# An earlier finishing chain and earlier expert tasks beside a selective scan on one Trainium2 core

## The chip, the cores and the metric

The kernel runs on one core of one Trainium2 chip. A core has TensorE (PE: matmul; its weight loads are listed apart as PEld), VectorE (DVE), ScalarE (ACT), GpSimd (POOL) and SyncE (SP, which only issues transfers here), each with an instruction queue of its own that runs in order, and DMA engines. Engines meet through semaphores. The metric is the device time of one launch in microseconds (us), the median of several runs.

## What is computed

Four batch elements, each with 256 positions and 256 channels. First a selective state-space block (Mamba) over a context, gated by the normalised input; then a layer norm and a mixture of 8 experts of which the best 2 are averaged.

```python
u = silu(conv(in_proj(ctx)))                    # per element: 256 channels x 256 positions
delta, B, C = softplus(dt_proj(dt_lo)), ...     # from x_proj(u); 16 states per channel
state = state * exp(delta * A) + (delta * u) * B    # scan over the 256 positions
y = (state * C).sum(states) + D * u
x = x + tanh(g_xattn) * y * silu(layernorm(x))
h = layernorm(x)
top2 = top_k(h @ gate_w + gate_b, 2)
x = x + tanh(g_ffn) * mean over top2 of relu(h @ expert_w[e] + expert_b[e])
```

All eight experts are computed for every position, and a mask of zeros and ones picks two.

## The kernel before, in words

Channel and state together make 4096 rows per element. They are worked in 32 steps (`STEPS`), 8 per element (`SB`), and each step in two banks of 128 x 512 (`NU`), 64 banks in all. A bank's number is what the change's few words call a unit; element b's own scan fills banks 16b to 16b+15. For bank m:

- TensorE spreads delta*u and delta over the rows (`spread_unit(m)`, L966: one matmul into `du_ps`, one into `delta_ps`). It runs two banks ahead: at bank k it issues the spread of k+2, which waits for the scan of k-1 to give its buffer back (L982).
- ScalarE makes `da = exp(delta*A)` (`exp_delta`, L572, also two ahead).
- VectorE multiplies by B one bank ahead (`make_dbu(m+1)`, L768, at bank m), then scans (`scan(m)`, L777).
- GpSimd multiplies a finished step by C (`scale_states(i)`, L530, 128 x 1024), in order with its other work.
- TensorE sums the 16 states into `y_ps` (`sum_states`, L989, 8 matmuls, with 2 more of D*u where a half of an element begins). At step i it sums step i-3 (`SUM_LAG`), in the last element step i-2 (`SUM_LAG_LAST`); `sums_at` (L110) says which.

When an element's last step is summed its finishing chain starts: `gate` (VectorE), `yt` (TensorE transposes), `residual` (VectorE: x1 and its statistics), four small GpSimd instructions for the norm, `normalize` (ScalarE), `xt` (TensorE transposes, ScalarE copies), `logits` (TensorE), `choose` (VectorE: best two; then the masks, on GpSimd for elements 0 and 1 in `choose_mask`, on VectorE for 2 and 3). Then 16 expert tasks (2 position tiles x 8 experts): three groups of matmuls on TensorE (L1040, L1042) and one masked relu on ScalarE (L672); GpSimd adds the relus of a tile (`fold`, `add`, `sum`), VectorE adds them onto x1 (`finish`, L851), SP stores.

Two hand-made tables place all this while the next element scans. `schedule()` puts the chain's parts at offsets from the next element's first bank (`FINISH`, and `FINISH_2` for element 2) and the experts from `UNITS_FROM` on, 16 tasks over 13 banks (for element 2 from `UNITS_FROM_2`). `PREPARE` puts the preparation of elements 2 and 3 (projections `dt_lo`, `b_rep`, `c_rep`, `dt0`, `dt1`, then softplus and the split into three parts that are sent through DRAM for the spread) at negative offsets from their own first bank. Element 3's preparation so falls, for TensorE, on banks 22 to 26. Each engine walks the table bank by bank; GpSimd walks it by steps, scale first, then the step's tasks. What does not fit ahead of bank 64 goes to the tail: element 3's own chain, with left expert tasks of element 2 between its parts (`AHEAD`), and then element 3's 16 expert tasks.

TensorE's projections, transposes, logits and expert results share two PSUM slots (`work`, `open_slot` L331), in the order of the table: a task waits until the task two before it has been read out.

Of the kernel before, what the change touches and what calls it, by code (L numbers as in the profile page):

```python
# [26 lines left out]
NB = 4  # L27
# [12 lines left out]
SB = H * NK  # L40
# [19 lines left out]
SUM_LAG = 3  # L60
SUM_LAG_LAST = 2
# [22 lines left out]

Z_BANK = 3

FINISH = (("gate", 4), ("yt", 5), ("residual", 6), ("normalize", 8), ("xt", 9), ("logits", 10), ("choose", 11))
FINISH_2 = (("gate", 3), ("yt", 4), ("residual", 5), ("normalize", 7), ("xt", 8), ("logits", 9), ("choose", 10))
UNITS_FROM = 14
UNITS_IN = 13  # L90
UNITS_FROM_2 = 11
UNITS_IN_2 = 13
FINISH_LAG = 4

# [3 lines left out]
def bank_of(b, unit):  # L98

    if b == NB - 2:  # L100
        return NU * SB * (b + 1) + UNITS_FROM_2 + unit * UNITS_IN_2 // UNITS
    return NU * SB * (b + 1) + UNITS_FROM + unit * UNITS_IN // UNITS


def finish_of(b, tile):

    return (bank_of(b, tile * NE + NE - 1) + FINISH_LAG + 1) // NU * NU


def sums_at(i):  # L110

    def until(step):
        return step - (SUM_LAG if step < (NB - 1) * SB else SUM_LAG_LAST) + 1

    return range(max(until(i - 1), 0), max(until(i), 0))


def summed_late(b, tile):

    return finish_of(b, tile) >= NU * STEPS  # L120


def extra(b, unit):

    tile, e = divmod(unit, NE)
    late = summed_late(b, tile)
    if late:
        return {NE // 2 - 1: [("fold_late", b, tile)], NE - 1: [("combine", b, tile)]}.get(e, [])
    return {NE // 2 - 1: [("fold", b, tile)], NE - 3: [("add", b, tile)], NE - 1: [("sum", b, tile)]}.get(e, [])


def schedule():


    banks = NU * SB
    last = NB * banks
    at = [[] for _ in range(last + 1)]
    at[Z_BANK].append(("z_gates", None))
    for b in range(1, NB):
        for name, bank in PREPARE_1 if b == 1 else PREPARE:  # L140
            at[(0 if b == 1 else banks * b) + bank].append((name, b))
    left, sums = [], []
    for b in range(NB - 1):
        for name, bank in FINISH_2 if b == NB - 2 else FINISH:
            at[banks * (b + 1) + bank].append((name, b))
        for unit in range(UNITS):
            bank = bank_of(b, unit)
            if bank < last:
                at[bank].append(("expert", b, unit))
                if summed_late(b, unit // NE):  # L150
                    sums += extra(b, unit)
                else:
                    at[bank] += extra(b, unit)
            else:
                left += [("expert", b, unit)] + extra(b, unit)
        for tile in range(NT):
            if not summed_late(b, tile):
                at[finish_of(b, tile)].append(("finish", b, tile))

    b = NB - 1  # L160
    tail = at[last]
    tail.append(("gate", b))
    for name, ahead in AHEAD:
        count = 0
        while count < ahead:
            count += left[0][0] == "expert"
            tail.append(left.pop(0))
        tail.append((name, b))
        if name == "residual":
            tail += [sums.pop(0), ("normalize", b)] if sums else [("normalize", b)]  # L170
        if name == "xt":
            tail += sums
    tail += left
    for unit in range(UNITS):
        tail += [("expert", b, unit)] + extra(b, unit)
    return at


SCHEDULE = schedule()


def flamingo_block(nc, ctxt, inpt, xpt, dtwt, vecs, ident_in, pick_in, gather_in, direct_in, x_in, ew_in, eb_in, out):
    es = ExitStack()
    with es:
        def sb(name, shape, dt=F32):
            return es.enter_context(nc.sbuf_tensor(name, shape, dt))
# [71 lines left out]
        logits = sb("logits", [P, NT, NE])  # L258
# [45 lines left out]
        def v(name, i=None):  # L304
            s = vec[:, COLS[name]]
            return s if i is None else s[:, i:i + 1]
# [9 lines left out]
        for task in all_tasks:  # L316
            kind, b = task[0], task[1]
# [105 lines left out]
        def _(pool):  # L423
# [42 lines left out]
            def scale_and_bias(b):  # L466

                if b == NB - 1:
                    pool.wait_ge(x1_last, 1)
                    nc.gpsimd.tensor_tensor(rstd2[:, b, :], var_eps2[:, b, :], v("power")[:, 0:NT],  # L470
                                            ALU.pow).then_inc(x1_rstd, 1)
                    return
                pool.wait_ge(x1_moments, b + 1)
                nc.gpsimd.tensor_scalar(var_eps2[:, b, :], moments2[:, b, :, 1], EPS, 1.0, ALU.add,
                                        ALU.mult).then_inc(x1_var, 1)
                pool.wait_ge(x1_var, b + 1)
                nc.gpsimd.tensor_tensor(rstd2[:, b, :], var_eps2[:, b, :], v("power")[:, 0:NT],
                                        ALU.pow).then_inc(x1_rstd, 1)
                pool.wait_ge(x1_rstd, b + 1)
                nc.gpsimd.tensor_tensor(mean_rstd2[:, b, :], moments2[:, b, :, 0], rstd2[:, b, :],  # L480
                                        ALU.mult).then_inc(x1_mean, 1)
                pool.wait_ge(x1_mean, b + 1)
                nc.gpsimd.tensor_scalar(bias2[:, b, :], mean_rstd2[:, b, :], -1.0, 1.0, ALU.mult,
                                        ALU.mult).then_inc(x1_bias, 1)

            def choose_mask(b):

                if b >= NB - 2:
                    return
                pool.wait_ge(top_found, b + 1)  # L490
                nc.gpsimd.tensor_copy(top_f[:], top_at[:, :, 0:2]).then_inc(top_cast, 1)
                pool.wait_ge(top_cast, b + 1)
                for m, place in ((mask0, 0), (mask1, 1)):
                    for t in range(NT):
                        nc.gpsimd.tensor_scalar(m[:, t, :], v("iota"), top_f[:, t, place:place + 1], None,
                                                ALU.is_equal).then_inc(top_matched, 1)
                pool.wait_ge(top_matched, 2 * NT * (b + 1))
                nc.gpsimd.tensor_tensor(mask[:, b], mask0[:], mask1[:], ALU.add).then_inc(masks_done, 1)
# [17 lines left out]
            def sum_experts(b, t):  # L516

                tile = b * NT + t
                for e in (NE - 2, NE - 1):
# [5 lines left out]
                nc.gpsimd.tensor_tensor(relu_of(b, t, 0, 1), relu_of(b, t, 0, 1), relu_of(b, t, 1, 2),  # L525
                                        ALU.add).then_inc(experts_summed, 1)

            run = {"rest": rest, "low": low, "choose": choose_mask, "fold": fold,
                   "add": add_experts, "sum": sum_experts}
            def scale_states(i):  # L530
                b = i // SB
                pool.wait_ge(scanned, NU * (i + 1))
                c_wide = c_rep[:, b % 3, :].rearrange("p (a l) -> p a l", a=1).broadcast_to([P, NJ, L])
                strips = state[:, i % RING, :].rearrange("p (j l) -> p j l", j=NJ)
                nc.gpsimd.tensor_tensor(strips, strips, c_wide,  # L535
                                        ALU.mult).then_inc(scaled, 1)
# [4 lines left out]
            for i in range(STEPS):  # L541

                for task in SCHEDULE[NU * i] + SCHEDULE[NU * i + 1]:
                    if task[0] == "residual":
                        scale_and_bias(task[1])
                if i < STEPS - 1:
                    scale_states(i)
                for task in SCHEDULE[NU * i] + SCHEDULE[NU * i + 1]:
                    if task[0] in run:
                        run[task[0]](*task[1:])  # L550
# [579 lines left out]
```

## Time and profile before

| | |
|---|---|
| median of 3 runs | 213.6 us (211.93 to 214.93) |
| profiled execution, its own time | 214.09 us |
| its span, first to last instruction | 212.3 us |
| mean granted TensorE clock | 0.876 of full speed |
| busy: PE, DVE, ACT, POOL | 177.6, 174.8, 124.9, 121.0 us |
| start of the first scan (bank 0) | 27.79 us |
| end of the scan of bank 63 | 178.43 us |
| last matmul of the experts issued | from 207.70 us on |

A clock of 1.00 is TensorE's upper level, 2.4 GHz, and 0.50 its lower, 1.2 GHz. Busy time is an average over stages that differ; what counts below is which engine waits for which at a given bank.

### The profile page before, as it was taken

How to read it: one execution, taken by the hardware profiler on the slowest of the kernel's cores; microseconds unless marked ns; L12 is line 12 of the kernel's file. 1: busy time of each engine (PE TensorE's matmuls, PEld its weight loads, DVE VectorE, ACT ScalarE, POOL GpSimd, SP SyncE). 2: the span in 40 equal slices, each digit the busy share in tenths (PEclk: the TensorE clock that was granted, in tenths of full speed). 3: DMA queues.
4: the chain of work that ended last, by engine and by line, in shares of the span. 5: the costliest groups of instructions: out<-in, count | busy, mean ns of one | idle time of the engine just before them, and what ended most of it. 6: DMA issues, size and time to landing. Idle time of an engine off the chain costs nothing.

```text
span 212.3 us, 2992 instructions
## 1 busy us (share of the span) xinstructions
PE 177.6 (84%) x990; PEld 103.3 (49%) x990; DVE 174.8 (82%) x286; ACT 124.9 (59%) x278; POOL 121.0 (57%) x95
## 2 busy tenths in 40 slices
PE   7769999129827898887899998599999997889993
PEld 6238875013302122442556655155665754668872
DVE  0598289987999999969998999969899998694424
ACT  2537477996951762776568486545659652334442
POOL 0043226748690976996099999998968683200000
PEclk9976999757975555995999999789999999999998
DMA  6900033771340103050010303200000000000000
GB/s 201 324 1 3 25 99 88 193 293 52 99 133 15 49 0 102 0 148 0 3 52 0 100 0 99 77 25 0 0 3 25 2 2 28 0 25 25 0 28 25
DMA packets 17215, 12.43 MB, mean 59 GB/s; under 512 B 1736, under 2 KB 16560, under 8 KB 17072
## 3 DMA queue, kind: packets, MB, share of 16 engines
q1 hardware_dynamic: 15872, 11.14, 17.7%
q10 hardware_dynamic: 1328, 1.10, 1.6%
q8 instruction: 8, 0.13, 0.2%
q14 instruction: 7, 0.06, 0.1%
HBM read 8.03 MB, written 4.19 MB: 58 GB/s over the span
## 4 chain that ended last, share of the span: by engine, by line
PE 50%; DVE 17%; issue 12%; ACT 10%; POOL 8%; DMA 2%; POOLq 1%; SPq 0%; DVEq 0%; ACTq 0%
PE work L1042 16%; PE work L943 6%; PE y_ps L1001 5%; DVE state L784 5%; POOL state L535 5%; DVE du_ps L775 4%; PE du_ps L959 3%; PE delta_ps L959 3%; PE delta_ps L927 3%; PE work L1040 3%; ACT da L580 3%; ACT gate_z L593 2%; PE du_ps L962 2%; PE delta_ps L962 2%; PE y_ps L999 2%
## 5 line engine op out<-in xcount | busy, mean ns | idle before, releaser
L535 POOL TENSOR_TENSOR state<-state,c_rep 128x1024 f32<-128x1024 f32 x31 | 73.0, 2359 | 25.6 <-DVE state L784 25.4
L784 DVE TENSOR_TENSOR_SCAN state<-da,du_ps 128x512 f32<-128x512 f32 x64 | 77.3, 1208 | 0.8 <-ACT da L580 0.8
L580 ACT ACTIVATE da<-delta_ps,a_neg 128x256 f32<-128x256 f32 x128 | 53.1, 472 | 25.1 <-PE delta_ps L959 20.8
L1042 PE MATMUL work<-ew,xnt 128*128 128x256 f32 x256 | 64.3, 380 | 0.0
L672 ACT ACTIVATE relus<-work,mask 128x256 f32<-128x256 f32 x64 | 30.3, 473 | 40.4 <-PE work L1042 38.9
L775 DVE TENSOR_TENSOR du_ps<-du_ps,b_rep 128x512 f32<-128x512 f32 x64 | 43.5, 680 | 8.8 <-PE du_ps L959 4.0
L1042 PEld LDWEIGHTS work<-ew,xnt 128*128 128x128 f32 x256 | 44.1, 193 | 8.4
L959 PE MATMUL du_ps<-stack,spread 96*128 96x512 bf16 x60 | 25.8, 430 | 19.4 <-DVE state L784 14.9
L959 PE MATMUL delta_ps<-stack,spread 96*128 96x512 bf16 x60 | 26.0, 433 | 1.3 <-ACT da L580 1.3
L1001 PE MATMUL y_ps<-state,gather 128*32 128x256 f32 x256 | 24.2, 459 | 1.2 <-DVE state L916 1.2
L959 PEld LDWEIGHTS du_ps<-stack,spread 96*128 96x128 bf16 x60 | 6.2, 103 | 35.5 <-DVE state L784 17.2
L1040 PE MATMUL work<-eb_rows,ones 128*128 128x256 bf16 x64 | 17.8, 279 | 0.0
L943 PE MATMUL work<-u,w_xp 128*128 128x256 f32 (+1 forms) x48 | 15.4, 454 | 2.7 <-ACT u L586 2.7
L1001 PEld LDWEIGHTS y_ps<-state,gather 128*32 128x32 f32 x256 | 5.5, 117 | 16.5 <-issue 14.6
L943 PEld LDWEIGHTS work<-u,w_xp 128*128 128x128 f32 (+1 forms) x48 | 7.8, 175 | 9.7 <-issue 8.3
L453 POOL TENSOR_TENSOR vals_rest<-vals,parts 128x1024 f32<-128x1024 f32 (+1 forms) x5 | 8.7, 1736 | 6.6 <-ACT parts L636 6.6
L1040 PEld LDWEIGHTS work<-eb_rows,ones 128*128 128x128 bf16 x64 | 6.3, 98 | 10.5 <-issue 7.4
L463 POOL TENSOR_TENSOR parts<-vals_rest,parts 128x1024 bf16<-128x1024 f32 (+1 forms) x5 | 8.7, 1742 | 4.3 <-ACT parts L643 4.3
L927 PE MATMUL delta_ps<-ones 128*128 128x128 bf16 x110 | 9.6, 268 | 1.0 <-POOL ones L424 1.0
L738 DVE SCALAR_TENSOR_TENSOR conv<-delta_ps,vec,conv 128x510 f32<-128x510 f32 (+2 forms) x6 | 4.1, 741 | 7.4 <-ACT conv L569 7.3
L927 PEld LDWEIGHTS delta_ps<-ones 128*128 128x128 bf16 x110 | 9.1, 124 | 1.8 <-POOL ones L424 1.0
L959 PEld LDWEIGHTS delta_ps<-stack,spread 96*128 96x128 bf16 x60 | 6.1, 102 | 5.2 <-ACT da L580 2.1
(98 smaller groups left out, 201.8 us busy)
## 6 DMA issues: line engine op xcount, KB each, us to landing
turn<-parts SPq DMA_DIRECT2D x9, 256.0 KB, 2.6
stack<-turn SPq DMA_DIRECT2D x18, 128.0 KB, 2.9
ew<-ew_in SPq DMA_DIRECT2D x1, 2048.0 KB, 8.2
xs<-x_in ACTq DMA_DIRECT2D x1, 1024.0 KB, 8.4
out<-x SPq DMA_DIRECT2D x8, 128.0 KB, 1.7
turn<-parts SPq DMA_DIRECT2D x6, 128.0 KB, 1.9
stack<-turn SPq DMA_DIRECT2D x12, 64.0 KB, 2.1
ctx<-ctxt SPq DMA_DIRECT2D x2, 256.0 KB, 4.7
```

The costliest lines, as they stand in the source:

```text
L453: nc.gpsimd.tensor_tensor(vals_rest[:, :, hs], vals[:, :, hs], parts[:, b % 2, 0, :, hs], ALU.subtract).then_inc(rest_done, 1)
L535: nc.gpsimd.tensor_tensor(strips, strips, c_wide, ALU.mult).then_inc(scaled, 1)
L580: ins = nc.scalar.activation(da[:, m % DA_RING, cols], delta_ps[:, m % 2, cols], ACT.Exp, scale=a_neg[:, at:at + 1])
L672: nc.scalar.activation(relus[:, tile % 2, e * DI:(e + 1) * DI], ps, ACT.Relu, scale=mask[:, b, unit // NE, e:e + 1]).then_inc(free_of("exp ...
L775: nc.vector.tensor_tensor(bank, bank, b_wide, ALU.mult).then_inc(dbu_done, 1)
L784: nc.vector.tensor_tensor_scan(state[:, m // NU % RING, cols], da[:, m % DA_RING, :], du_ps[:, m % DU_RING, :], 0.0, ALU.mult, ALU.add).th ...
L927: nc.tensor.matmul(delta_ps[:, 0, 0:P], ones[:], ones[:], start=True, stop=True)
L943: ins = nc.tensor.matmul(ps[0:cols.stop - cols.start, :], w_xp[:, h, cols], u[:, b, h, :], start=(h == 0), stop=(h == H - 1))
L959: return nc.tensor.matmul(bank, spread[:, k, :], stack[:, b % 2, which, strips, :], start=True, stop=True)
L1001: ins = nc.tensor.matmul(y_ps[j * STRIP:(j + 1) * STRIP, h, :], gather[:, k, :], state[:, i % RING, j * L:(j + 1) * L], start=False, stop= ...
L1040: nc.tensor.matmul(ps, ones[:], eb_rows[:, cols], start=True, stop=False)
L1042: ins = nc.tensor.matmul(ps, xnt[:, b, t, k, :], ew[:, k, cols], start=False, stop=(k == 1))
```

## The change

The chain's offsets move from 4..11 (element 2: 3..10) to 2..8 for all three elements, with `logits` and `choose` in one bank. The experts of elements 0 and 1 start at offset 10 in place of 14, those of element 2 at 9 in place of 11. So that the gate can stand at offset 2, the last step of each element is summed at the next element's second step, with the step before it, two steps behind in place of three. Within a bank the chain's parts are put ahead of everything else (a stable sort). GpSimd makes the masks of a step ahead of that step's multiplication by C, not after it.

```diff
-FINISH = (("gate", 4), ("yt", 5), ("residual", 6), ("normalize", 8), ("xt", 9), ("logits", 10), ("choose", 11))
-FINISH_2 = (("gate", 3), ("yt", 4), ("residual", 5), ("normalize", 7), ("xt", 8), ("logits", 9), ("choose", 10))
-UNITS_FROM = 14
+FINISH = (("gate", 2), ("yt", 3), ("residual", 4), ("normalize", 6), ("xt", 7), ("logits", 8), ("choose", 8))
+UNITS_FROM = 10
 UNITS_IN = 13
-UNITS_FROM_2 = 11
+UNITS_FROM_2 = 9
@@ sums_at
-        return step - (SUM_LAG if step < (NB - 1) * SB else SUM_LAG_LAST) + 1
+        early = step >= (NB - 1) * SB or (step - SUM_LAG_LAST + 1) % SB == 0
+        return step - (SUM_LAG_LAST if early else SUM_LAG) + 1
@@ schedule
-        for name, bank in FINISH_2 if b == NB - 2 else FINISH:
+        for name, bank in FINISH:
+    for tasks in at[:last]:
+        tasks.sort(key=lambda task: task[0] not in chain)
@@ gpsimd
-            run = {"rest": rest, "low": low, "choose": choose_mask, "fold": fold,
+            run = {"rest": rest, "low": low, "fold": fold,
@@ gpsimd, ahead of scale_states(i)
+                    if task[0] == "choose":
+                        choose_mask(task[1])
```

## Rows read from the trace of the kernel before

**Rows 1.** Windows: stretch, length, busy us (count) of PE, PEld, DVE, ACT, POOL, clock.

```profile
80.50:83.00 2.50, 2.46 (x12) 1.14 (x13) 2.50 (x5) 0.84 (x2) 2.35 (x1) 0.50 0.50 127
85.00:90.00 5.00, 4.34 (x25) 2.24 (x23) 5.00 (x7) 3.85 (x10) 4.69 (x4) 1.00 0.00 0
...
164.00:178.40 14.40, 14.38 (x96) 9.16 (x94) 14.23 (x24) 8.28 (x20) 10.20 (x6) 1.00 0.02 7
...
188.00:208.60 20.60, 20.60 (x108) 16.36 (x107) 10.14 (x28) 9.47 (x20) 0.00 (x0) 1.00 0.06 20
```

**Rows 2.** Timeline of TensorE in the tail (start, us): two expert tasks in sequence.

```profile
206.62 0.27 PE L1040 MATMUL work<-eb_rows,ones 128*128 128x256 bf16 x1
...
207.59 0.27 PE L1040 MATMUL work<-eb_rows,ones 128*128 128x256 bf16 x1
```

**Rows 3.** Timeline of VectorE: gate, residual and choice of element 0.

```profile
78.07 0.69 DVE L792 TENSOR_TENSOR ctx<-y_ps,gate_z 128x512 f32<-128x512 f32 x1 [0.47 <-PE y_ps L1001]
78.68 0.69 DVE L775 TENSOR_TENSOR du_ps<-du_ps,b_rep 128x512 f32<-128x512 f32 x1
...
82.11 0.85 DVE L797 SCALAR_TENSOR_TENSOR x<-work,tanh_g,xs 128x256 f32<-128x256 f32 x2
...
83.82 0.67 DVE L775 TENSOR_TENSOR du_ps<-du_ps,b_rep 128x512 f32<-128x512 f32 x1
...
85.53 0.67 DVE L775 TENSOR_TENSOR du_ps<-du_ps,b_rep 128x512 f32<-128x512 f32 x1
...
94.10 0.18 DVE L825 TENSOR_TENSOR logits<-work,vec 128x16 f32<-128x16 f32 x1 [1.64 <-PE work L1028]
```

**Rows 4.** Timeline of TensorE beside that chain.

```profile
73.50 1.08 PE L1001 MATMUL y_ps<-state,gather 128*32 128x256 f32 x8
74.51 0.61 PE L959 MATMUL du_ps<-stack,spread 96*128 96x512 bf16 x1
...
80.54 0.61 PE L959 MATMUL du_ps<-stack,spread 96*128 96x512 bf16 x1 [0.61 <-DVE state L784]
...
84.88 0.39 PE L959 MATMUL du_ps<-stack,spread 96*128 96x512 bf16 x1
...
85.33 1.03 PE L943 MATMUL work<-u,w_xp 128*128 128x256 f32 x4
86.19 0.38 PE L959 MATMUL du_ps<-stack,spread 96*128 96x512 bf16 x1
...
89.46 0.93 PE L1018 MATMUL work<-ident,xn 128*128 128x128 f32 x4 [0.61 <-ACT xn L654]
...
90.75 0.64 PE L1001 MATMUL y_ps<-state,gather 128*32 128x256 f32 x8
91.32 1.13 PE L950 MATMUL work<-dt_lo,w_dt 8*128 8x256 f32 x4
93.03 1.03 PE L1028 MATMUL work<-vec,xnt 128*128 128x8 f32 x8 [0.59 <-ACT sp_relu L617]
```

**Rows 5.** Timeline of VectorE: the longest later wait, two finishes, a fix-up.

```profile
38.73 2.71 DVE L753 TENSOR_TENSOR sp_fix<-sp_exp,sp_rest 128x512 f32<-128x512 f32 x1
...
137.54 0.46 DVE L854 SCALAR_TENSOR_TENSOR x<-relus,half_tanh,x 128x256 f32<-128x256 f32 x1
...
141.42 0.70 DVE L775 TENSOR_TENSOR du_ps<-du_ps,b_rep 128x512 f32<-128x512 f32 x1 [1.69 <-PE du_ps L959]
...
175.29 2.01 DVE L854 SCALAR_TENSOR_TENSOR x<-relus,half_tanh,x 128x256 f32<-128x256 f32 x1
```

**Rows 6.** Timeline of GpSimd: products with C, a fold, the split.

```profile
36.07 4.83 POOL L535 TENSOR_TENSOR state<-state,c_rep 128x1024 f32<-128x1024 f32 x2
...
112.73 1.27 POOL L504 TENSOR_TENSOR relus<-relus 128x512 f32<-128x512 f32 x1
...
127.44 2.13 POOL L463 TENSOR_TENSOR parts<-vals_rest,parts 128x1024 bf16<-128x1024 f32 x1
...
174.67 2.35 POOL L535 TENSOR_TENSOR state<-state,c_rep 128x1024 f32<-128x1024 f32 x1
```

More of the change, by code:

```diff
@@ L141, in schedule @@
             at[(0 if b == 1 else banks * b) + bank].append((name, b))
-    left, sums = [], []
+    left, sums, chain = [], [], [name for name, _ in FINISH]
     for b in range(NB - 1):
-        for name, bank in FINISH_2 if b == NB - 2 else FINISH:
+        for name, bank in FINISH:
             at[banks * (b + 1) + bank].append((name, b))
```

## The prediction

> **What bounds the kernel now.** I read the windows by stage first, then VectorE's timeline from scan to scan, then TensorE's and GpSimd's beside it, and the waits last. In the tail the windows show TensorE at 20.60 of 20.60 us at clock 1.00 [rows 1]: one expert task after another, 207.59 - 206.62 = 0.97 us each [rows 2], 25 of them from bank 64 on. In the loop VectorE sets the pace: a bank costs it 85.53 - 83.82 = 1.71 us [rows 3], and it leaves this pace only for its other tasks (gate 0.61, residual 1.71, choice 0.77) and where it waits. After bank 16 it waits 6.1 us in all: 2.1 in element 0's chain (0.47 at the gate, 1.64 at the choice [rows 3]), 4.0 behind, of which 1.69 in one place [rows 5]. All these are waits for TensorE. Its clock is 0.50 just behind the first gate and 1.00 later [rows 1], and in the last stretch of the loop both engines are full, 14.38 and 14.23 of 14.40 us [rows 1]. So TensorE is late in bursts, and a task moved to another bank counts by what TensorE has in that bank.
>
> **The tail.** Nine expert tasks of element 2 were left for it; starting at bank 57 in place of 59, seven are. 2 x 0.97 = 1.95 us go. What must cover element 3's choice still does: three left tasks and its first expert, 4 x 0.97 = 3.9 us, against a choice that begins up to 0.7 us later, as one fold of relus (0.69) now stands ahead of it on VectorE; it had nearly 2 us to spare. Bounds: -1.95, or 0 if that cover failed.
>
> **The gate of element 0 (bank 18).** Two sums now stand ahead of the gate where one did. A sum takes 74.51 - 73.50 = 1.01 us at this clock [rows 4], so the wait of 0.47 becomes 1.5: +1.0. (At the upper clock a sum is 91.32 - 90.75 = 0.57: +0.5 at the least.) The gate starts at 78.07 - 2 x 1.71 + 1.01 = 75.66.
>
> **The wait ahead of bank 24's scan.** After the gate (0.61) VectorE does scans 19 and 20, the residual (82.11 to 83.82: 1.71) and scan 21, to 83.11. TensorE's bank 22 can start only then (some 0.1 later, at 83.25) and holds what it held before: a spread, the D*u pair, a sum and element 3's dt_lo, 84.88 - 80.54 = 4.34 us, nearly all at 0.50 [rows 1, 4]. Before, the residual stood in this bank on VectorE and covered it; now it stands two banks earlier. The spread for bank 25 starts at 83.25 + 4.34 = 87.6 and its product with B can begin 0.4 later, 88.0; VectorE is there at 83.11 + 2 x 1.71 = 86.5. +1.5; 0 if the clock were at its upper level by then, +2.0 if it rises later than in this row. I take the row.
>
> **The choice (bank 24).** Its logits stand in the same bank. From 87.6 TensorE has a spread (84.88 to 85.33: 0.45), the transposes xt (0.93 busy, some 0.8 before the next can follow), a wait of about 0.65 because b_rep's slot is read out by ScalarE only after an exp, b_rep (85.33 to 86.19: 0.86), a spread (0.53), a sum (0.57) and the logits (93.03 to 94.10: 1.07) [rows 3, 4]: 4.9 us, to 92.5. VectorE, held to 88.0, has scanned by 89.7 and waits 2.8, where it waited 1.64: +1.1 (+0.5 at least, if bank 22 is short).
>
> **Two preparations and two experts in one bank (26).** dt0 and dt1 fill both PSUM slots; the next task got its slot 93.03 - 91.32 = 1.71 us after dt0 began [rows 4], waiting for ScalarE. The next tasks are now the first two experts, 1.95 us. Spread 0.53, sum 0.57, 1.71 and 1.95: the spread for bank 29 starts 4.9 us after scan 25, its product can begin at 5.3; VectorE is there after 2 x 1.71 = 3.4. +1.9; +1.1 if the slots cost nothing, +2.9 if the pause ahead of bank 26 puts the clock down. No such burst was there before. In all, element 0's chain: +5.5, bounds +2.1 and +7.2.
>
> **Elements 1 and 2 (from bank 31 on).** Worked in the same way from bank to bank at the upper clock, the waits come to 0.2 (gate 1), 1.0 (choice 1: logits in its own bank behind a sum), 2.25 in banks 42 to 51, where experts fill TensorE and VectorE has little else, 0.35 (gate 2) and 0.6 (choice 2): 4.4 against 4.0. The four finishes took 0.46 to 2.01 [rows 5], 4.15 above four short ones: they are long when GpSimd is in a product (175.29 to 177.30, beside one from 174.67 to 177.02 [rows 6]). Laid beside GpSimd's new order they exceed by 1.1, 0.8, 0.1 and 0.4: -1.7. In all -1.3; bounds -5 (no wait, no long finish) and +2.
>
> A rule of the Trainium skill bears on this ("SBUF — State Buffer", "SBUF: two separate sides"): VectorE and GpSimd share a port pair that is held for a whole instruction, and the other blocks. By it the fold that moves beside element 3's delta would hold one of that task's instructions up to 1.27 us longer, and the sum would be 1.3 us higher; the row of the fix-up below leans the same way.
>
> **Costed at nothing.** The masks of element 1 wait on GpSimd behind a sum and the last split, 2.13 us [rows 6], and so come about 2 to 4 us after scan 41; ScalarE, which waits for them, has its exp for bank 44 done by then and needs the next at about 6. The last split is also 2 us later against the scans; its way through DRAM (a transfer out and one back, medians of 2.6 and 2.9 us in the page's list of issues) ends within a microsecond of when TensorE needs it at bank 46. If that cover fails: up to +1.5. The earlier sums ask GpSimd for the product two banks sooner; it is done within 2.4 us of the scan, and 3.4 us are given. The stores are behind no one.
>
> **Sum:** -1.95 + 5.5 - 1.3 = +2.25 us. On the profiled execution, 214.09 us (a span of 212.3 and 1.8 around it, 0.5 above the median): 216.3; on the median of 213.6: **215.9 us**, 1% slower.
>
> **The rivals.**
> - Faster. Element 3's scan (banks 48 to 63) is set by TensorE, which is at 14.38 of 14.40 us [rows 1]. It loses 3 of 20 expert tasks there, 2.9 us, and 2 in the tail; if the bursts of bank 22 to 26 hid too, the time is 213.6 - 4.9 = 208.7. Against it: VectorE is at 14.23 of the same 14.40. It decides if VectorE's own work there is under TensorE's new sum.
> - No difference but the tail. The waits only change places, and 213.6 - 1.95 = 211.7. For it: 0.47 and 1.64 go as well, and TensorE has the same tasks in all. Against it: bank 26.
> - Slower. The clock stays at 0.50 through banks 22 to 26, every term there at its upper end: +7.2 - 1.3 - 1.95 = +4, and a late split 1.5 more: 219.1. It decides if the clock is not at 1.00 by about 88 us.
> - GpSimd beside delta. A fix-up instruction took 2.71 us beside two products of GpSimd [rows 5, 6], where its like takes 0.69; the first fold now falls on element 3's delta at bank 30. The fold takes 1.27 [rows 6]: +1.3, 217.2.
>
> **How the numbers follow.** The likeliest case, bursts that cost about what the rows say, has 0.46; the tail alone 0.20; the lower clock 0.16; GpSimd beside delta 0.08; the faster case 0.10. A measurement of this kernel can tell about 2% from no change (209.3 to 217.9). Faster by more: the faster case, little else: 0.09. Slower by more: most of the clock case, a part of GpSimd's and the upper end of the likeliest: 0.24. Within 2%: 0.67. The range takes in the tail case (211.7) and the clock case (219.1) and leaves the faster one out: 210.8 to 219.4. The likeliest case's own range is 213.5 to 218.
>
> **What would show it.** In the profile after: 23 expert tasks of 0.97 from bank 64 on, in place of 25; VectorE waiting about 1.5 us ahead of the first gate, 1.5 at the product for bank 25, 2.8 at the first choice and 1.9 at the product for bank 29; element 3's delta starting some 5 us later than its 100.0 us; waits of about 4 us from there to the last gate, so the last gate some 4 us later than 180.5. I am wrong if the first experts at bank 26 leave VectorE without a wait, if the clock is up before bank 22, or if the scans of banks 48 to 63 take several microseconds less.

## The result and the profile after

| | before | after |
|---|---|---|
| median of 4 runs | 213.35 us (211.93 to 214.93) | 220.98 us (220.82 to 221.44) |
| profiled execution, its span | 214.09, 212.3 us | 221.44, 219.7 us |
| VectorE: scan 0 to scan 15 | 40.1 us | 40.2 us |
| scan 15 to scan 31 (element 0 is finished) | 36.9 us | 45.5 us |
| scan 31 to scan 63 (elements 1 and 2) | 72.5 us | 73.2 us |
| scan 63 to the end (the tail) | 35.1 us | 34.2 us |

The ratio is 1.038, with an interval of 1.032 to 1.044: slower. Ratios leave out executions that the chip itself disturbed, medians are over all of them, and the profiled executions of e2, e4 and e9 below were such ones, so that of theirs only large differences are read. The stages are worked out from the starts of these scans in VectorE's timeline. Scan 0 starts at 27.79 us before and 26.60 after; this start, which the change doesn't touch, lay anywhere from 24.1 to 28.3 us in the kernels below, so stages say more than ends. All of the loss, 8.6 us, lies in one stage, in which element 0 is finished.

VectorE's timeline of the kernel after shows its waits (start, duration, line, operation; in brackets the idle time before it and what released it). They answer to [rows 3, 5].

```profile
74.50 0.69 DVE L797 TENSOR_TENSOR ctx<-y_ps,gate_z 128x512 f32<-128x512 f32 x1 [1.31 <-PE y_ps L1006]
...
87.27 0.70 DVE L780 TENSOR_TENSOR du_ps<-du_ps,b_rep 128x512 f32<-128x512 f32 x1 [1.81 <-PE du_ps L964]
...
91.98 0.17 DVE L830 TENSOR_TENSOR logits<-work,vec 128x16 f32<-128x16 f32 x1 [2.90 <-PE work L1033]
...
101.48 0.70 DVE L780 TENSOR_TENSOR du_ps<-du_ps,b_rep 128x512 f32<-128x512 f32 x1 [3.51 <-PE du_ps L964]
...
107.76 1.64 DVE L758 TENSOR_TENSOR sp_fix<-sp_exp,sp_rest 128x512 f32<-128x512 f32 x1
...
120.38 0.69 DVE L797 TENSOR_TENSOR ctx<-y_ps,gate_z 128x512 f32<-128x512 f32 x1 [1.32 <-PE y_ps L1006]
...
134.99 0.18 DVE L830 TENSOR_TENSOR logits<-work,vec 128x16 f32<-128x16 f32 x1 [0.72 <-PE work L1033]
...
142.73 0.70 DVE L780 TENSOR_TENSOR du_ps<-du_ps,b_rep 128x512 f32<-128x512 f32 x1 [1.36 <-PE du_ps L964]
...
151.13 0.70 DVE L780 TENSOR_TENSOR du_ps<-du_ps,b_rep 128x512 f32<-128x512 f32 x1 [1.38 <-PE du_ps L964]
...
172.15 0.17 DVE L830 TENSOR_TENSOR logits<-work,vec 128x16 f32<-128x16 f32 x1 [1.08 <-PE work L1033]
```

The first four are element 0's gate, the product for bank 25 (ahead of bank 24's scan), the choice and the product for bank 29: 9.53 us of waiting, where the stage had 2.11 before [rows 3]. With the fix-up, 1.64 in place of the 0.69 that it took at this place before, that is 7.4 + 0.95 = 8.4 of the 8.6 us.

The largest wait, 3.51 us, is TensorE's bank 26. TensorE's timeline of the kernel after:

```profile
94.61 0.39 PE L964 MATMUL du_ps<-stack,spread 96*128 96x512 bf16 x1 [1.26 <-DVE state L789]
94.84 0.38 PE L964 MATMUL delta_ps<-stack,spread 96*128 96x512 bf16 x1
95.14 0.64 PE L1006 MATMUL y_ps<-state,gather 128*32 128x256 f32 x8
95.72 1.12 PE L955 MATMUL work<-dt_lo,w_dt 8*128 8x256 f32 x4
97.43 0.27 PE L1045 MATMUL work<-eb_rows,ones 128*128 128x256 bf16 x1 [0.59 <-ACT sp_relu L622]
97.54 1.87 PE L1047 MATMUL work<-ew,xnt 128*128 128x256 f32 x4
99.20 0.42 PE L1045 MATMUL work<-eb_rows,ones 128*128 128x256 bf16 x1
99.41 1.81 PE L1047 MATMUL work<-ew,xnt 128*128 128x256 f32 x4
101.06 0.38 PE L964 MATMUL du_ps<-stack,spread 96*128 96x512 bf16 x1
```

The windows of the kernel after give the clock (stretch, length, busy us and count of PE, PEld, DVE, ACT, POOL, clock, DMA share, GB/s):

```profile
80.00:86.00 6.00, 3.90 (x15) 1.56 (x16) 5.42 (x9) 2.40 (x6) 4.10 (x6) 0.50 0.33 87
86.00:88.00 2.00, 2.00 (x8) 0.72 (x6) 0.73 (x2) 0.78 (x3) 2.00 (x2) 0.67 0.00 0
88.00:96.00 8.00, 5.88 (x39) 3.36 (x40) 5.03 (x12) 4.12 (x12) 4.88 (x8) 1.00 0.37 100
...
98.00:100.00 2.00, 2.00 (x7) 1.46 (x6) 0.00 (x0) 0.49 (x2) 1.95 (x1) 0.50 0.00 0
...
102.00:104.00 2.00, 2.00 (x16) 0.97 (x16) 2.00 (x4) 1.86 (x6) 0.00 (x0) 1.00 0.00 0
...
116.00:118.00 2.00, 2.00 (x6) 1.05 (x6) 1.69 (x3) 0.81 (x2) 2.00 (x2) 0.50 0.00 0
```

TensorE comes to bank 26 after 1.26 us without work, stands 0.59 more for a PSUM slot, and has its clock fall from 1.00 to 0.50 just as the two experts begin: they take 99.20 - 97.43 = 1.77 and 101.06 - 99.20 = 1.86 us where two in the tail take 0.97 each [rows 2]. VectorE does nothing from 98 to 100. The clock falls a second time by 116, behind element 3's delta, during which TensorE idles 2.54 us. The kernel before had a low clock at nearly the same time, but only spreads and sums lay in it. Its windows there:

```profile
95.00:101.00 6.00, 4.47 (x22) 1.21 (x21) 6.00 (x7) 3.94 (x10) 3.92 (x7) 0.50 0.00 0
```

VectorE is busy for 6.00 of these 6.00 us: there the low clock made it wait for nothing.

### The profile page after: what moved, and what is told of

It is laid out like the page before. It is cut to its first block, busy times and chain, and to the rows that moved or that the text cites. A ratio compares the mean times of both kernels' runs of the same rounds, so it can differ in the third digit from the quotient of the medians.

```text
span 219.7 us, 2992 instructions
## 1 busy us (share of the span) xinstructions
PE 177.4 (81%) x990; PEld 103.7 (47%) x990; DVE 173.3 (79%) x286; ACT 124.5 (57%) x278; POOL 121.2 (55%) x95
## 4 chain that ended last, share of the span: by engine, by line
PE 47%; DVE 31%; issue 10%; ACT 7%; DMA 2%; POOL 1%; POOLq 1%; SPq 0%; DVEq 0%; ACTq 0%
PE work L1047 16%; DVE state L789 11%; PE y_ps L1006 6%; DVE du_ps L780 6%; PE work L948 4%; PE du_ps L964 4%; PE delta_ps L964 3%; DVE conv L743 3%; PE work L1045 3%; PE delta_ps L932 2%; ACT da L585 2%; PE delta_ps L940 2%; DMA ctx<-ctxt 2%; ACT gate_z L598 2%; PE du_ps L967 2%
## 5 line engine op out<-in xcount | busy, mean ns | idle before, releaser
L1047 PE MATMUL work<-ew,xnt 128*128 128x256 f32 x256 | 68.5, 398 | 0.0
L1047 PEld LDWEIGHTS work<-ew,xnt 128*128 128x128 f32 x256 | 46.5, 202 | 9.4 <-issue 0.8
L1006 PE MATMUL y_ps<-state,gather 128*32 128x256 f32 x256 | 22.4, 437 | 0.0
L1045 PE MATMUL work<-eb_rows,ones 128*128 128x256 bf16 x64 | 18.3, 286 | 4.1 <-DVE x L802 3.1
L948 PE MATMUL work<-u,w_xp 128*128 128x256 f32 (+1 forms) x48 | 14.5, 433 | 4.1 <-ACT u L591 3.1
L948 PEld LDWEIGHTS work<-u,w_xp 128*128 128x128 f32 (+1 forms) x48 | 7.3, 164 | 10.4 <-issue 9.2
L932 PE MATMUL delta_ps<-ones 128*128 128x128 bf16 x110 | 8.2, 245 | 1.4 <-POOL ones L427 1.0
L932 PEld LDWEIGHTS delta_ps<-ones 128*128 128x128 bf16 x110 | 7.7, 112 | 2.0 <-POOL ones L427 1.0
```

The lines of the kernel that those rows point to most:

```text
L932: nc.tensor.matmul(delta_ps[:, 0, 0:P], ones[:], ones[:], start=True, stop=True)
L948: ins = nc.tensor.matmul(ps[0:cols.stop - cols.start, :], w_xp[:, h, cols], u[:, b, h, :], start=(h == 0), stop=(h == H - 1))
L1006: ins = nc.tensor.matmul(y_ps[j * STRIP:(j + 1) * STRIP, h, :], gather[:, k, :], state[:, i % RING, j * L:(j + 1) * L], start=False, stop= ...
L1045: nc.tensor.matmul(ps, ones[:], eb_rows[:, cols], start=True, stop=False)
L1047: ins = nc.tensor.matmul(ps, xnt[:, b, t, k, :], ew[:, k, cols], start=False, stop=(k == 1))
```

## The experiments

Each kernel is the changed one with the edit shown, unless said otherwise. Stages are in us, as in the table above. The four runs of e5 (214.10, 214.40, 217.62 and 218.32 us) gave no ratio.

| kernel | median | ratio to before, interval | 15 to 31 | 31 to 63 | 63 to end |
|---|---|---|---|---|---|
| e1_first_old | 211.04 | 0.991, 0.987 to 0.994 | 35.8 | 74.0 | 34.1 |
| e2_rest_old | 227.33 | 1.066, 1.058 to 1.075 | 45.4 | 80.1 | 36.8 |
| e3_experts_late | 224.65 | 1.056, 1.049 to 1.063 | 42.3 | 78.4 | 35.1 |
| e4_prep_early | 222.31 | 1.034, 1.024 to 1.043 | 45.3 | 73.3 | 35.2 |
| e5_clock_up | 216.01 | none | 40.0 | 73.0 | 34.1 |
| e6_prep_moved | 215.19 | 1.011, 1.006 to 1.016 | 39.0 | 73.2 | 34.2 |
| e7_sort_alone | 213.56 | 1.000, 0.995 to 1.005 | 35.9 | 75.0 | 35.1 |
| e8_stair | 216.11 | 1.013, 1.008 to 1.017 | 35.8 | 77.9 | 33.7 |
| e9_both | 213.37 | 0.993, 0.983 to 1.002 | 39.3 | 73.0 | 35.2 |
| e10_masks_after | 221.09 | 1.040, 1.034 to 1.047 | 44.1 | 74.3 | 35.3 |
| e11_first_half | 216.47 | 1.014, 1.004 to 1.023 | 35.8 | 75.9 | 35.2 |
| e12_last_only | 219.02 | 1.031, 1.025 to 1.037 | 36.8 | 78.9 | 34.9 |

### Which element's chain costs it

**Element 0 as before, the rest changed.**

```diff
+FINISH_0 = (("gate", 4), ("yt", 5), ("residual", 6), ("normalize", 8), ("xt", 9), ("logits", 10), ("choose", 11))
+UNITS_FROM_0 = 14
@@ offsets of b == 0 from FINISH_0 and UNITS_FROM_0; its last sum late again
-        early = step >= (NB - 1) * SB or (step - SUM_LAG_LAST + 1) % SB == 0
+        early = step >= (NB - 1) * SB or (step - SUM_LAG_LAST + 1) % SB == 0 and step != SB + 1
```

> Element 0's chain, its sums and its experts stand where they stood before (offsets 4 to 11, experts from 14); elements 1 and 2 keep the change. Theory A: the loss sits in banks 18 to 31, where element 0's earlier chain and first experts meet element 3's preparation on TensorE; there the changed kernel lost 8.6 us against the one before (scan of bank 31 at +7.6 where that of bank 18 was at -1.0). Then this is 221 - 8.6, about 212 to 213.5 us, and delta of element 3 starts near 100 us. Rival B: the loss comes from what holds for all elements (masks ahead of the product on GpSimd, the sort, experts packed against the next chain); then it stays at 217 us or more.

211.04 us: the loss is gone, and the stage from 15 to 31 is 1.1 us under that of before. The kernel is faster than both, though than the one before by 0.9% only. But element 1's choice now waits. VectorE's and then TensorE's timeline of this run:

```profile
125.16 0.17 DVE L834 TENSOR_TENSOR logits<-work,vec 128x16 f32<-128x16 f32 x1 [2.74 <-PE work L1037]
```

```profile
121.98 0.28 PE L1049 MATMUL work<-eb_rows,ones 128*128 128x256 bf16 x1 [0.57 <-ACT xnt L669]
122.10 1.03 PE L1051 MATMUL work<-ew,xnt 128*128 128x256 f32 x4
122.96 0.38 PE L968 MATMUL du_ps<-stack,spread 96*128 96x512 bf16 x1
123.18 0.38 PE L968 MATMUL delta_ps<-stack,spread 96*128 96x512 bf16 x1
123.49 0.64 PE L1010 MATMUL y_ps<-state,gather 128*32 128x256 f32 x8
124.06 1.06 PE L1037 MATMUL work<-vec,xnt 128*128 128x8 f32 x8
```

An expert of element 0, whose experts run to bank 42 as in the kernel before, stands between the chain's transposes and its logits.

**Element 0 changed, the rest as before.**

```diff
@@ elements 1 and 2: offsets 4 to 11 and 3 to 10 as before, their last sums late again
-UNITS_FROM = 10
+UNITS_FROM_0 = 10
+UNITS_FROM = 14
-UNITS_FROM_2 = 9
+UNITS_FROM_2 = 11
```

> The other half: element 0 as changed, elements 1 and 2 with their old chains, sums and experts (so nine expert tasks are left for the tail again). Theory A: the loss stays whole, and the tail's gain of some 1.5 to 2 us goes: 221 to 222.5 us. Rival B: with two of three elements put back, 216 us or less.

227.33 us, a miss: undoing elements 1 and 2 costs 6 us more, not nothing. The new waits lie in banks 36 to 48.

**Only element 2 changed**, **a stair** (experts from 14, 12 and 9), and **only the sort** on the kernel before.

```diff
 e12: -        for name, bank in FINISH:
      +        for name, bank in FINISH if b == NB - 2 else FINISH_0:
      -UNITS_FROM = 10
      +UNITS_FROM = 14
 e8:  -        for name, bank in FINISH:
      +        for name, bank in (FINISH_0, FINISH_1, FINISH)[b]:
      @@ FINISH_0 the offsets 4 to 11, FINISH_1 the offsets 3 to 10
      +UNITS_FROM_0 = 14
      -UNITS_FROM = 10
      +UNITS_FROM = 12
 e7, on the kernel before:
      +    for tasks in at[:last]:
      +        tasks.sort(key=lambda task: task[0] not in chain)
```

> The sort and the masks as changed, but only element 2's chain, sums and experts at their new offsets; elements 0 and 1 as before. It tells whose part of the change gains. If the gain of the run with elements 1 and 2 changed (2 us) is that of the tail, which this one has too: 211 to 212 us. If an early chain only pays where the experts ahead of it end earlier as well, element 2's choice at bank 56 meets element 1's last experts (until 58) and waits 2 to 3 us: 213 to 215.

> Chain and experts a step earlier with each element: element 0 as before (4 to 11, experts from 14), element 1 in between (3 to 10, experts from 12), element 2 as changed (2 to 8, experts from 9). The run with elements 1 and 2 as changed waited 1.1 and 2.7 us around element 1's choice at bank 40, because element 0's last experts lie there. If that overlap is the reason, half of it goes: 209 to 210.5 us; if it comes from the early chain itself, 211 as there.

> The kernel before, with one part of the change alone: within a bank the chain's parts stand ahead of all else. In the run with element 0's chain at its old offsets the wait of 1.64 us at element 0's choice was gone, as its logits then stand ahead of dt0 and dt1. If the sort does that alone: 211.5 to 212.5 us. If it also costs (an expert's relu behind normalize, a preparation behind a transpose), 213 or more.

219.02, 216.11 and 213.56 us. In the first, element 2's choice waits 2.74 us, because element 1's experts reach bank 58; that wait was foreseen, the time of 219.02 was not (213 to 215). In the stair it waits 2.35, with waits of 2.19 and 1.68 ahead of it: a miss, an earlier chain gains nothing where its choice still stands among experts of the element before. The sort alone takes away the first choice's 1.64 us [rows 3], but VectorE's timeline of that run has a new one:

```profile
123.08 0.70 DVE L778 TENSOR_TENSOR du_ps<-du_ps,b_rep 128x512 f32<-128x512 f32 x1 [3.07 <-PE du_ps L962]
```

The sort also accounts for what e1 gains in the stage from 15 to 31: 35.8 us there, 35.9 with the sort alone. Behind scan 31, e1 takes 74.0 + 34.1 = 108.1 us, the kernel before 72.5 + 35.1 = 107.6, the sort alone 75.0 + 35.1 = 110.1. So the early chains and early experts of elements 1 and 2 make up for what the sort costs there, and by these stages gain nothing over the kernel before; at element 0 the same pair costs 8.6 us.

### Why element 0 is the exception

Two things meet element 0's chain and first experts in banks 16 to 28: element 3's projections, and a low clock (0.50 from 70 to 86 us and from 98 to 100).

**The clock held up.** Dummy matmuls keep TensorE busy, 84 in all, written into a delta buffer that the next spread overwrites; they are extra work and leave the output as it is.

```diff
+FILL = {16: 6, 17: 10, 19: 6, 20: 12, 21: 30, 25: 20}
@@ behind TensorE's tasks of a bank `at` that is in FILL
+                        pe.wait_ge(da_ready, at + 2)
+                        for _ in range(FILL[at]):
+                            nc.tensor.matmul(delta_ps[:, (at + 1) % 2, 0:P], ones[:], ones[:], start=True, stop=True)
```

> The whole change, and 84 more small matmuls of ones (into the delta bank that stands free), behind TensorE's tasks of banks 16, 17, 19, 20, 21 and 25, where it idles, so that its clock is at 1.00 when bank 22 begins and stays there at bank 26. Theory C (the clock: the same tasks at 0.50 take twice as long, and that makes the bursts): the waits of 1.3 (gate 0), 1.8, 2.9 and 3.5 us become about 0.5, 0, 2 and 1.9: near 216 us. Rival (the collision of tasks alone, at any clock): the waits stay, 220 us or more. If the clock does not rise by it, nothing is learnt of either, and the time is 221.

**Element 3's projections moved away**, ahead of the chain.

```diff
+EARLY = {"dt_lo": -32, "b_rep": -31, "c_rep": -30, "dt0": -27, "dt1": -27}
+            bank = EARLY.get(name, bank) if b == NB - 1 else bank
```

> The whole change, element 3's dt_lo, b_rep, c_rep at banks 16, 17, 18, ahead of the transposes yt, and dt0, dt1 at 21, so that no preparation waits for a PSUM slot that the residual frees (which put 3.2 us of idle TensorE into the run with them at 17, 19, 20, 21). Theory A (collision in banks 22 to 26): the wait ahead of bank 24 goes, the choice waits 1 to 2, the product for bank 29 up to 1.5; about 215 to 216 us. Rival (clock alone): the waits sum to 6 us or more again and the time stays near 221.

**Both**, with the dummies placed anew (`FILL = {19: 8, 20: 22, 21: 14, 24: 8, 25: 26, 31: 40}`).

> The whole change with both remedies: element 3's projections at banks 16 to 18 and 21, and 118 small matmuls of ones behind TensorE's tasks of banks 19, 20, 21, 24, 25 and 31 to keep its clock at 1.00. From the scan of bank 15 to the end of the span the kernel before took 144.5 us, the changed one 152.9, the one with the clock up 147.1, the one with the projections moved 146.3. Theory (two separate causes that share some of the time: the clock, and the projections in the chain's banks): the product for bank 29 no longer waits, the choice 1, gate 1 under 0.5: 143 to 144.5 on that stretch. Rival (the two remedies take away the same waits): 146 there, as each alone.

The window over element 0's chain with the clock held up (columns as above), and its two waits of VectorE:

```profile
69.00:106.00 37.00, 30.55 (x239) 18.85 (x236) 32.49 (x49) 22.73 (x53) 24.97 (x21) 1.00 0.16 42
```

```profile
86.83 0.18 DVE L831 TENSOR_TENSOR logits<-work,vec 128x16 f32<-128x16 f32 x1 [2.35 <-PE work L1034]
...
94.64 0.70 DVE L781 TENSOR_TENSOR du_ps<-du_ps,b_rep 128x512 f32<-128x512 f32 x1 [1.83 <-PE du_ps L965]
```

With the projections moved, VectorE's timeline and TensorE's bank 26, whose experts again ran into a low clock (0.50 from 90 to 92 us):

```profile
85.78 0.17 DVE L832 TENSOR_TENSOR logits<-work,vec 128x16 f32<-128x16 f32 x1 [1.08 <-PE work L1035]
...
93.58 0.70 DVE L782 TENSOR_TENSOR du_ps<-du_ps,b_rep 128x512 f32<-128x512 f32 x1 [1.81 <-PE du_ps L966]
```

```profile
89.52 0.28 PE L1047 MATMUL work<-eb_rows,ones 128*128 128x256 bf16 x1
89.64 1.74 PE L1049 MATMUL work<-ew,xnt 128*128 128x256 f32 x4
91.17 0.42 PE L1047 MATMUL work<-eb_rows,ones 128*128 128x256 bf16 x1
```

| wait of VectorE, us | as changed | clock held | projections moved | both |
|---|---|---|---|---|
| gate 0 and bank 24's scan | 3.12 | 0 | 0 | 1.77 |
| choice 0 | 2.90 | 2.35 | 1.08 | 0.55 |
| product for bank 29 | 3.51 | 1.83 | 1.81 | 0 |

At bank 29 the two causes add: the clock is worth 3.51 - 1.83 = 1.68 and the projections 3.51 - 1.81 = 1.70, and with both gone the wait is. The choice is mostly the projections' (2.90 - 1.08 = 1.8). For the gate and bank 24's scan the clock has to be read beside the waits. Two windows with the projections moved, then one with both edits:

```profile
69.00:72.00 3.00, 3.00 (x26) 1.49 (x25) 2.98 (x4) 2.20 (x6) 3.00 (x3) 1.00 0.29 81
...
78.00:81.00 3.00, 2.49 (x7) 0.97 (x5) 3.00 (x5) 2.20 (x6) 2.66 (x4) 0.50 0.55 144
```

```profile
69.00:72.00 3.00, 3.00 (x9) 1.32 (x8) 2.05 (x3) 1.00 (x3) 3.00 (x3) 0.50 0.18 54
```

Ahead of the gate the clock is at 1.00 in the first, and the gate, which starts at 71.81, waits for nothing. In the run with both it is at 0.50, and the gate waits 1.77, with 0.95 more at the product for bank 19. It is so in all eight kernels with element 0's early gate: where the clock ahead of it is at 0.50 (as changed, e2, e3, e9) it waits 1.31 to 1.77, where it is at 1.00 (e4, e5, e6, e10) it waits for nothing. In e10 the projections have not been moved (1.00 from 67 to 75 us, gate at 71.56). So what the moved projections give back at the gate is the clock's; why the clock is up there in some runs was not traced. Bank 24's scan needs only one cause removed: it waits for nothing with the projections moved, though the clock is at 0.50 from 78 to 81.

In the stage from 15 to 31 each edit alone gives back 5.5 or 6.5 of the 8.6 us, and the stages behind it stay as they were (73.0, 73.2; 34.1, 34.2). Both together give back 6.2 as profiled, no more than one alone, and the stretch from scan 15 to the end takes 147.5 us, above what either forecast said. The 2.72 us at and ahead of the gate use up what bank 29 and the choice gain; without them the stage would be 39.3 - 2.7 = 36.6, an estimate. The profiled execution took 214.81 us, the others 210.19, 211.93 and 215.39. By its ratio the kernel with both (0.983 to 1.002) is faster than that with the projections moved (1.006 to 1.016) and no different from the one before, but no profile shows the whole loss gone from this stage.

**The projections one or two banks later than with them moved**, at 17, 19 and 20, so that two of the three stand behind the chain's first transposes.

```diff
+EARLY = {"dt_lo": -31, "b_rep": -29, "c_rep": -28, "dt0": -27, "dt1": -27}
```

> The whole change, but element 3's projections dt_lo, b_rep, c_rep, dt0, dt1 move from banks 22 to 26 to banks 17, 19, 20 and 21, where TensorE idles. Theory A: the three waits of 1.8, 2.9 and 3.5 us shrink to about 0.3, 1 and 1; 215 to 217 us. If the clock alone makes those waits (0.50 in banks 18 to 23 and 26 to 28) and it is not the collision, they stay and so does 220 us or more.

222.31 us. TensorE's timeline shows what took the gain:

```profile
79.29 1.19 PE L950 MATMUL work<-u,w_xp 128*128 128x256 f32 x2 [3.24 <-DVE x L804]
```

`b_rep` waits 3.24 us for the PSUM slot of `yt`, which VectorE's residual reads out only at its own place; every spread queued behind it is late, and the clock is at 0.50 from 79 to 91 us. The median is no better than the change's.

**The experts late, the chain early.**

```diff
-UNITS_FROM = 10
+UNITS_FROM = 14
-UNITS_FROM_2 = 9
+UNITS_FROM_2 = 11
```

> The early chain and the early sums for all elements, but experts from 14 and 11 as before. It splits theory A into its parts. If the experts behind dt0 and dt1 at bank 26 cost what the wait ahead of bank 28's scan shows (3.5 us, and 1 us of the fold beside delta), and the chain itself the rest (0.8 at the gate, 1.8 ahead of bank 24, 1.3 at the choice), this is near 217 us: 4.5 less for the experts, 1.5 to 2 more in the tail, and less in banks 32 to 36. If the chain alone makes the loss, 221 or more; if the experts alone, 214 to 215.

224.65 us, a miss. Where it acts, it does what it should; VectorE's timeline:

```profile
98.55 0.70 DVE L780 TENSOR_TENSOR du_ps<-du_ps,b_rep 128x512 f32<-128x512 f32 x1 [1.26 <-PE du_ps L964]
...
104.83 0.69 DVE L758 TENSOR_TENSOR sp_fix<-sp_exp,sp_rest 128x512 f32<-128x512 f32 x1
...
131.68 0.17 DVE L830 TENSOR_TENSOR logits<-work,vec 128x16 f32<-128x16 f32 x1 [2.74 <-PE work L1033]
...
172.60 0.17 DVE L830 TENSOR_TENSOR logits<-work,vec 128x16 f32<-128x16 f32 x1 [2.74 <-PE work L1033]
```

Bank 29's wait falls from 3.51 to 1.26 and the fix-up is short again, so the stage gains 3.2 us. But choices 1 and 2 now wait 2.74 each, as in e1, for the experts of the element before.

### The masks, and a version in between

```diff
 e10: masks again behind the product with C
 e11: FINISH_0 as in e1, with
+UNITS_FROM_0 = 12
@@ tail: expert results of element 2 added behind element 3's choice
-        if name == "xt":
+        if name == "choose":
```

> The whole change but for the masks, which GpSimd makes after the product with C again. It was costed at nothing: then 221 us as with the change, within 1%. If the masks come in the way of the product (element 0's waits for the choice, 2.9 us late), 219 or less; if the old place makes ScalarE wait for them in front of element 1's first experts, 223 or more.

> Built on the run with element 0's chain at its old offsets (211.0 us), with two differences: element 0's experts from 12 in place of 14, so that they end at bank 40, where element 1's choice stands, and in the tail the late sums of element 2 behind the choice, so that VectorE reads the logits at once (in the changed kernel TensorE waits 0.56 us there for the logits' slot). If the waits of 1.1 and 2.7 us ahead of and at element 1's choice come from element 0's last experts, 208 to 209.5 us; if they stay, 210.5.

The masks' place makes no difference to the time: 221.09 against 220.98, with overlapping intervals. Experts of element 0 from bank 12 were meant to clear choice 1 and did not: it waits 2.74, as one still stands in its banks, and 1.76 is new after scan 33; 216.47 us is a miss, 5 us over e1. In its tail the 0.56 us wait named below went, but the clock fell there instead and two experts took 1.66 and 1.93 us.

## Why the prediction was wrong

The direction was right; the size was not: +7.6 us on the medians, not +2.25, and outside the range. On the spans it is 7.4 = 8.6 + 1.2 - 1.4 - 1.0: from scan 18 to 31, from there to the last gate, from that gate to the end, and the 1.0 by which scan 15 and 18 came earlier. Against the terms of the forecast these are 3.1 too much for element 0, 2.5 for elements 1 and 2 and 0.55 for the tail.

- **Element 0's chain: +5.5 forecast, +8.6 measured.** Three of its terms held. The gate waits 1.31 (1.5 forecast), the product for bank 25 1.81 (1.5), the choice 2.90 (2.8). The gate's held because the clock was low there, as in the row it was taken from: where the clock is up, in e10, the gate waits for nothing. The step that failed is "two preparations and two experts in one bank (26)": 3.51, not 1.9. The mechanism was right, and the forecast is what the run with the clock held up shows, 1.83. The term took its experts at 0.97 us; they took 1.77 and 1.86, together 1.68 more, and 1.9 + 1.68 = 3.6. Its own upper bound named the pause that puts the clock down and then priced it at 2.9. (The upper ends that it names for the four terms, 1.0, 2.0, 1.1 and 2.9, add up to 7.0, not 7.2.)
- **The clock rival asked at the wrong place.** It was to decide by whether the clock is at 1.00 by about 88 us. It was, from 88 to 96, and then fell again ahead of the experts. What a low clock costs depended here on what lay in it: 1.68 us at bank 26, nothing in the window of before with its 6.00 busy us of VectorE.
- **GpSimd beside delta** was a rival with 0.08 and came true beside the rest. The fold runs from 107.40 to 108.85, and the fix-up that starts in between takes 1.64 where it took 0.69: +0.95, against 1.3 forecast for it. It is short in e1 and e3, where the fold isn't there. The Trainium skill's rule ("SBUF — State Buffer", "SBUF: two separate sides"), that the shared port pair is held for the whole of an instruction, agrees with these rows: the fix-up ends 0.55 us after the fold.
- **Elements 1 and 2: -1.3 forecast, +1.2 measured** from scan 31 to the last gate. This is the second step that failed, by its waits: 7.38, not 4.4. The finishes gained more than foreseen, together with VectorE's cast of the chosen indices behind element 2's choice (0.74 where it was 1.20): 3.0 against 1.7 us (finishes of 1.29, 0.46, 0.61 and 1.10, in sum 3.46 where it was 5.99). Gate 1 was put at 0.2 and waits 0.32 + 1.32, behind the second fall of the clock; banks 42 to 51 at 2.25, they hold 3.14; choice 2 and the bank ahead of it 1.47 in place of 0.6; the last gate 1.27 where it was 0.76. Why the last gate waits longer was not followed up.
- **The tail: -1.95 forecast, -1.4 measured.** Two tasks fewer, as said. The cover was argued for the masks; it failed for the logits' PSUM slot. TensorE's timeline of the kernel after:

```profile
196.87 0.27 PE L1045 MATMUL work<-eb_rows,ones 128*128 128x256 bf16 x1
...
198.40 0.28 PE L1045 MATMUL work<-eb_rows,ones 128*128 128x256 bf16 x1 [0.39 <-DVE logits L830]
```

  The next task starts 1.53 us later, not 0.97: +0.56. VectorE adds up element 2's last relus before it reads the logits.
- **Costed at nothing:** the masks ahead of the product, rightly (e10).

Of "the waits only change places" half was true: behind scan 31 the change is worth nothing on balance (31 to 63: +0.7, the tail: -0.9). That the 8.6 us come from element 0's earlier chain and experts is shown by e1. The waits in the table of four runs show two causes, element 3's projections and the low clock, both in the banks into which that chain and those experts were moved; 0.95 of it is the fold beside delta, which stays in all four (the fix-up takes 1.64 in each). How much belongs to each cause when both are there is not one number, since one wait hides the other: 5.5 and 6.5 alone, 6.2 together as profiled, 8.9 together by the estimate above. Open are e8's losses behind scan 47 in detail, and whether e1 with the projections moved as well would gain more; neither was tried. Of e1's 2 us, its profile shows 0.6 behind scan 15 (143.9 against 144.5 us to the end); the rest lies ahead, where the two kernels are alike, and was not traced.

## What to carry to other kernels

Before moving a burst of matmuls into a bank, read the granted clock of that bank and of the pause in front of it: a stretch at the lower level that cost nothing under spreads and sums nearly doubled the experts that were put into it (0.97 to 1.77 and 1.86 us). Ask of each task in an in-order queue who reads out the buffer that it needs, and where that reader stands in its own queue. Where one schedule serves several elements, work out each separately: what came out even at two of them lost 8.6 us at the third, because a preparation and a low clock lay in its banks. Read the clock again in every experiment: ahead of the same gate it was at 0.50 in four of these kernels and at 1.00 in four others.

## What the runs showed of the hardware that was not expected

- **Extra work made the kernel faster.** 84 matmuls that compute nothing held the clock at 1.00 for 37 us and shortened the stage from scan 15 to 31 from 45.5 to 40.0 us. Without them TensorE was never idle longer than 1.26 us between 88 and 98 us, and the clock fell all the same. The Trainium skill describes such a case in another kernel ("TensorE: Matmul & The Clock Gate", "A second HAM failure mode: psum-queue depth-cycling"): short idle times between groups make the clock swing between its two levels, and throughput is lost between the bursts. The rows here agree: 1.00, 0.50 and 1.00 again within 14 us.
- **A choice beside experts waited the same 2.74 us in five places**: element 1 in e1, e3 and e11, element 2 in e3 and e12 (in e8, 2.35). Where the experts of the element before have ended it waits 0.72 (element 1) or 1.08 (element 2).
